# A masked product of 32-position pieces, threshold masks and row-group scores in a gated decoder on eight cores

## What was changed

*First block.* Convolution and contraction change places: for one piece of 32 positions (eight of them) and four heads at a time, PE multiplies the keys of each head, laid block-diagonally in `kbd`, with the normed x (`score`, 32 matmuls on four row tiles of 32); DVE multiplies the result by a mask of lags of the ssm kernel (`weigh`, the diagonal D having been added by POOL), 1024 to 128 elements a piece; PE multiplies by the values (`gather`, 32 matmuls on four column tiles) straight into x1's place. The values are transposed from `kbd` on PE. `lags` is 576 KB where `toe` was 2 MB, `kbd` 512 KB where `crev` was 128 KB and `pk` held another copy of the context.

*FFN.* Half b of each weight is no longer rounded: DVE makes two masks from the raw weight, `tern` = (w > s/2) and `below` = -(w < -s/2), and PE multiplies by each. So 12 up matmuls per weight instead of 8, and 18 down instead of 12. ScalarE no longer rounds, DVE clamps only half a.

*Second attention.* K is normed into a padded `kz`, each head in a 32-row group, and transposed on PE after the down projection. Both RMS norms use ScalarE's Ln and Exp (x to the power -0.5). Scores are fp32 in units of two pieces, eight matmuls on four row tiles of 32, with no hi/lo split and no masked copies. `pvT` is copied, transposed and divided in three thirds.

```diff
# SP's queue
-            sp.dma_start(crev...); load_toe(0)
             sp.dma_start(pk[:, 0:PK_FIRST], pack[:, 0:PK_FIRST]).then_inc(s_x, 16)
-            load_toe(1); load_toe(2); ... load_toe(4)
+            sp.dma_start(kbd[:, 0:KB_FIRST], kbd_in[:, 0:KB_FIRST]).then_inc(s_kbd, 16)
+            sp.dma_start(lags, toe_in).then_inc(s_toe, 16)
+            sp.dma_start(kbd[:, KB_FIRST:], kbd_in[:, KB_FIRST:]).then_inc(s_kbd2, 16)
# POOL
+            pool.wait_ge(s_toe, 16)
+            nc.gpsimd.tensor_tensor(toe[:, :, 0:SB], toe[:, :, 0:SB], diag, ALU.add).then_inc(diag_added, 1)
# DVE
+            def weigh(b):
+                nc.vector.tensor_tensor(weighed(b), scored(b), toe[:, :, 0:WIDTHS[b]], ALU.mult).then_inc(conv_weighed, 1)
+            def clamp(w):
+                dve.wait_ge(pool_units, w + 1)
+                a = wraw[w][:, half_of(w, 0)]
+                nc.vector.tensor_scalar(a, a, ROUND + 1.0, ROUND - 1.0, ALU.min, ALU.max).then_inc(clamped, 1)
+            def masks(w):
+                nc.vector.tensor_scalar(tern[w][:, b], wraw[w][:, b], scales[:, w, 1:2], None, ALU.is_gt).then_inc(mask_hi, 1)
+                nc.vector.tensor_scalar(below[w], wraw[w][:, b], scales[:, w, 2:3], -1.0, ALU.is_lt, ALU.mult).then_inc(mask_lo, 1)
# PE, first block
+            def score(i):
+                for b in range(*BATCHES[i]):
+                    for n in range(CG):
+                        rows = slice(SB * n, SB * (n + 1))
+                        last = nc.tensor.matmul(scored(b)[:, n], kbd[rows, b * P:(b + 1) * P], xc[0][rows, SB * b:D],
+                                                start=True, stop=True, tile_position=(SB * n, 0), skip_group_check=True)
+                last.then_inc(conv_scored, 1)
+            score(0)
+            pe.wait_ge(v_ready, 1)
+            score(1)
+            pe.wait_ge(s_kbd2, 16)
+            pe.wait_ge(conv_weighed, 1)
+            score(2)
+            pe.wait_ge(conv_weighed, 3)
+            turn_values(3, 7, V0_BANK)
+            turn_values(7, 8, V1_BANK).then_inc(vT_done, 1)
+            weight_sums(0)
+            pe.wait_ge(v_ready, 2)
+            for b in range(NB):
+                last = gather(b)
# ScalarE, norms of k and q
+            nc.scalar.preload_act_table_set("natural_log_exp_and_others")
+            nc.scalar.activation(nrv[1], nss[1], ACT.Ln, scale=1.0 / AD, bias=qeps).then_inc(qln_done, 1)
+            nc.scalar.activation(nry[1], nrv[1], ACT.Exp, scale=-0.5).then_inc(qrs_done, 1)
# PE, second attention
+            def scores(u):
+                c, jp = u // 2, u % 2
+                for jj in range(2):
+                    for r in range(4):
+                        rows = slice(32 * r, 32 * (r + 1))
+                        last = nc.tensor.matmul(score_banks(2 * u + r // 2)[:, r % 2, jj], keys[rows, c, 2 * jp + jj, :],
+                                                qT[rows, c, :], start=True, stop=True, tile_position=(32 * r, 0),
+                                                skip_group_check=True)
+            scores(0)
+            pe.wait_ge(exp_done, 1)
+            scores(1)
+            values(0)
+            values(1)
+            pe.wait_ge(exp_done, 3)
+            scores(2)
```

More of the change, by code:

```diff
@@ L26 @@
 CH, HD = 16, 8
[L27 to L32, removed]
+SB = 32
+NB = D // SB
+CG = P // SB
+WIDTHS = [D - SB * b for b in range(NB)]
+BATCHES = [(0, 1), (1, 3), (3, NB)]
+BATCH_BANK = (0, 4, 0)
 HID = 682
@@ L189, in build @@
         at = plan["at"]
[L190 to L193, removed]
+        kbd = place("kbd", NB * P)
+        vbd = place("vbd", NB * P)
+        lags = place("lags", CG * D + CG * SB)
+        toe = lags[:, 0:CG * D].rearrange("p (g l) -> p g l", g=CG)
+        diag = lags[:, CG * D:].rearrange("p (g l) -> p g l", g=CG)
+        weighed_s = place("weighed_s", CG * sum(WIDTHS))
         end = plan["at"]
@@ L849, in _ @@
         def _(pe):
-            def transpose_tokens(n, *banks):
-                pe.wait_ge(xc_ready, n + 1)
-                for bank in banks:
-                    for k in range(KD):
-                        last = nc.tensor.transpose(two(bank)[:, k, :], xc[n][:, k * P:(k + 1) * P], ident)
-                    last.then_inc(xcT_done, 1)
             def keep_warm(bank, count, cols=P):
@@ new lines, in _ @@
+            turn_values(3, 7, V0_BANK)
[4 more added lines that the diff above has]
+                last = gather(b)
+            last.then_inc(conv_done, 1)
+            weight_sums(1)
+            pe.wait_ge(s_wkv, 16)
+            projection(0, K_BANK).then_inc(kproj_done, 1)
+            pe.wait_ge(xc_ready, 2)
+            for k in range(KD):
+                last = nc.tensor.transpose(two(T_BANK)[:, k, :], xc[1][:, k * P:(k + 1) * P], ident)
@@ L996, in values, with turn @@
                 last.then_inc(pv_done, 1)
+            def turn(t):
+                pe.wait_ge(pvT_ready, t + 1)
+                nc.tensor.transpose(ps[:, OV_BANKS[t], 0:P], pvT[:, t * P:(t + 1) * P], ident).then_inc(ov_done, 1)
+            pe.wait_ge(keys_taken, 2)
+            pe.wait_ge(qT_dve, 1)
             scores(0)
+            pe.wait_ge(exp_done, 1)
             scores(1)
-            for p in range(PIECES_A):
-                if p + 2 < PIECES_A:
-                    scores(p + 2)
-                values(p)
@@ L1004, in _ @@
-            keep_warm(3, 2)
-            pe.wait_ge(pvT_ready, 1)
-            for t in range(VT):
-                last = nc.tensor.transpose(ov_at[:, t].rearrange("p j c -> p (j c)"), pvT[:, t * P:(t + 1) * P], ident)
-            last.then_inc(ov_done, 1)
+            values(0)
+            values(1)
+            pe.wait_ge(qT_act, 1)
+            pe.wait_ge(exp_done, 3)
+            scores(2)
+            values(2)
+            values(3)
+            pe.wait_ge(exp_done, 5)
+            scores(3)
@@ L1011, in _ @@
+            values(4)
+            values(5)
+            turn(0)
+            values(6)
+            turn(1)
+            values(7)
+            keep_warm(3, 1)
+            turn(2)
             keep_warm(3, 9)
```

684 lines of the change are left out of this document (283 added, 401 removed).

## The computation

```
x = x + tanh(g_xattn[0]) * L0_xattn(ctx, ctx, layernorm(x), ssm_kernel, D, 8)
x = x + tanh(g_ffn[0])   * L0_ffn(layernorm(x), w1, w3, w2)
x = x + tanh(g_xattn[1]) * L1_xattn(layernorm(x), ctx, Wq, Wk, Wv)
x = x + tanh(g_ffn[1])   * L1_ffn(layernorm(x), gate_w, gate_b, ...)

# L0_xattn: 16 heads of 8, 128 = channels (16 x 8), 256 = positions l
kv  = einsum('bhil,bhjl->bijhl', k, v)             # products of channels
y   = causal convolution of kv with ssm_kernel[h]  # along l
out = einsum('bijhl,bhil->bjhl', y + kv * D[h], q)

# L0_ffn: weights become -1, 0 or 1 times their mean magnitude s, HIDDEN = 682
q = clip(round(w / s), -1, 1) * s
silu(x @ w1q.T) * (x @ w3q.T) @ w2q.T

# L1_xattn: 32 heads of 8; q and k get an RMS norm per head; softmax over 128 tokens of ctx
# L1_ffn: 16 experts, the best 4 of each row weighted, and a shared expert
```

## The kernel as it stood

| | us |
|---|---|
| median of 2 runs | 90.67 (90.63 to 90.71) |
| the profiled execution, whole | 90.59 |
| its span, slowest core (core 1) | 88.8 |
| its fastest core (core 2) | 84.3 |

### Profiler output for the unedited kernel

The page is one execution under the profiler, slowest core; times in us unless marked ns, Lnnn a source line. Parts: engine busy times, 40 slices in busy tenths (PEclk is TensorE's granted clock), DMA queues, the critical chain, the costliest instruction groups (busy, mean ns, idle before and its releaser), DMA issues.

```text
span 88.8 us, 1315 instructions; the slowest of 8 cores (84.3 to 88.8 us)
## 1 busy us (share of the span) xinstructions
PE 76.9 (87%) x461; PEld 62.5 (70%) x461; DVE 43.1 (49%) x133; ACT 38.0 (43%) x83; POOL 13.4 (15%) x30
## 2 busy tenths in 40 slices
PE   5940499985999899967899999999999999999970
PEld 5840499973998789856455986667677776779850
DVE  0507229598691798789900665642404221422110
ACT  6000020588773492365687622452343433426300
POOL 7104000534860480030000020000000000000000
PEclk9997556998556999999999999999999999999999
DMA  2899999999999999999999500000000000000001
GB/s 47 178 176 210 290 334 310 300 308 348 339 320 336 337 357 333 329 334 317 365 329 342 223 4 0 0 7 0 0 0 0 0 0 0 0 0 0 7 0 59
DMA packets 3750, 15.19 MB, mean 171 GB/s; under 512 B 416, under 2 KB 928, under 8 KB 2976
## 3 DMA queue, kind: packets, MB, share of 16 engines
q1 hardware_dynamic: 3744, 15.11, 54.0%
HBM read 14.97 MB, written 0.13 MB: 170 GB/s over the span
## 4 chain that ended last, share of the span: by engine, by line
PE 73%; DMA 9%; DVE 9%; ACT 2%; issue 2%; SPq 1%; POOL 1%
PE ps L1032 23%; PE ps L1058 12%; DMA toe<-in_ssm 9%; PE ps L860 8%; PE ps L872 5%; PE ps L917 4%; PE ps L873 3%; PE ps L1048 3%; PE ps L994 2%; PE ps L985 2%; PE ps L940 2%; PE ps L881 2%; PE ps L904 2%; DVE queries L774 2%; PE ps L854 1%
## 5 line engine op out<-in xcount | busy, mean ns | idle before, releaser
L1032 PE MATMUL ps<-wpair,xr 128*128 128x352 f32 x64 | 20.2, 461 | 0.0
L1032 PEld LDWEIGHTS ps<-wpair,xr 128*128 128x128 f32 x64 | 11.6, 190 | 5.3
L860 PE MATMUL ps<-ones 128*128 128x128 f32 x82 | 13.4, 316 | 1.0 <-DVE ones L616 1.0
L860 PEld LDWEIGHTS ps<-ones 128*128 128x128 f32 x82 | 12.0, 226 | 1.2 <-DVE ones L616 1.0
L872 PE MATMUL ps<-kv,toe 128*128 128x128 f32 x32 | 8.5, 354 | 4.6 <-DMA toe<-in_ssm 4.6
L1058 PE MATMUL ps<-wpair,gt 128*128 128x256 f32 x44 | 10.8, 379 | 0.0
L1058 PEld LDWEIGHTS ps<-wpair,gt 128*128 128x128 f32 x44 | 8.2, 190 | 2.0
L872 PEld LDWEIGHTS ps<-kv,toe 128*128 128x128 f32 x32 | 6.0, 235 | 5.0 <-DMA toe<-in_ssm 4.4
L810 DVE TENSOR_TENSOR pr<-ps,s 128x352 f32<-128x352 f32 x8 | 4.2, 525 | 10.5 <-PE ps L1032 10.5
L535 ACT ACTIVATE sg<-pr,rs3sq 128x352 f32<-128x352 f32 x8 | 4.7, 589 | 8.1 <-DVE pr L810 8.1
L820 DVE TENSOR_TENSOR gg<-sg,prob 128x352 f32<-128x352 f32 x8 | 4.2, 525 | 7.1 <-ACT sg L535 6.9
(11 more groups left out here) (158 smaller groups left out, 118.1 us busy)
## 6 DMA issues: line engine op xcount, KB each, us to landing
wpair<-in_pairs SPq DMA_DIRECT2D x6, 1088.0 KB, 25.8
wpair<-in_pairs SPq DMA_DIRECT2D x2, 960.0 KB, 20.7
toe<-in_ssm SPq DMA_DIRECT2D x3, 512.0 KB, 9.6
wf<-in_w SPq DMA_DIRECT2D x4, 341.0 KB, 10.7
wf<-in_w SPq DMA_DIRECT2D x2, 384.0 KB, 11.9
ctxp<-in_wkv SPq DMA_DIRECT2D x1, 640.0 KB, 13.3
wshared<-in_shared SPq DMA_DIRECT2D x1, 608.0 KB, 32.0
toe<-in_ssm SPq DMA_DIRECT2D x2, 256.0 KB, 5.8
```

The costliest lines, as they stand in the source:

```text
L860: nc.tensor.matmul(ps[:, bank, 0:cols].rearrange("p (r n) -> p r n", n=P), ones, ones.unsqueeze(1).broadcast_to([P, cols // P, P]), start= ...
L1032: last = nc.tensor.matmul(hbank(c, w)[:, 0:HE if c == SHARED else C2], a, b, start=n == 0, stop=n == len(terms[w]) - 1)
```

## Timing with the edit

New time over old: 0.963, so faster.

The changed kernel takes 86.94 us in the median (86.14 to 88.33, 11 runs), the kernel before 90.4 (10 runs): a ratio of 0.963, interval 0.957 to 0.969. The forecast was 88.2 us, 2.7% less. Medians are over all executions; ratios and intervals leave out those that fell into a slower state of the chip. The profiled execution takes 86.74 us where that of before took 90.59, and its slowest core is core 1 again.

The account below looks back on a forecast made before the run. Core 1, the slowest, was taken as the bound through its chain of waits, 90.59 us. A -0.95, B +1.05 and C -2.5 sum to -2.4, the rest unchanged: 88.2 us, own range 86.7 to 89.7, whole range 85.6 to 92.4.

Parts of the forecast that it names:

- A, first block: Stretch up to x1 on core 1: x1 at 19.8 instead of 20.75 us, -0.95.
- without that cover x1 waits for `gather`, about 1 us: First block: gather, value transposes and w1's sums lie under the masks; without them x1 waits about 1 us.
- B, the FFN: Stretch from x1 to the end of the down projection on core 1: 14.5 against 13.43 us, +1.05.
- the same for twelve would cost 1.5; I take 1.3: FFN of core 1: half clock slowed eight up matmuls before; for twelve now, 1.3 us added to 13.2 at full clock.
- C, second attention: Stretch from the down projection to the first MoE matmuls: -2.55 + 1.15 - 1.1 = -2.5 us.
- Last exp to x3: End of the second attention: copy, transpose and division of a third remain, 1.55 instead of 2.66 us, -1.1.
- The rule that was weighed: Second attention's scores: 3.07 times for four row tiles, 0.58 a unit; stretch C about 1.1 us shorter, sum 87.1.
- R2: Rival, chance 0.13: row tiles run one after another, 1.78 a score unit; +4.4 in C, +2.2 in A, 94.8 us.
- R1: Rival, chance 0.22: half clock through scores, gather and whole FFN; 2.9 instead of 1.3 in B, 1.0 in A, 90.8 us.
- R3: Rival, chance 0.15: clean run, no low clock in FFN (-1.3), no bubble in A (-0.5), lags near 7.5 (-1), 85.4 us.
- Cores with full clock had waits like these as well: Argument against R1's 90.8 us: in the kernel before, full-clock cores also had PE waits like core 1's 4.23 us.
- core 4 had clock 1.000 throughout: Argument for R3's 85.4 us: in the kernel before, core 4 had a mean granted clock of 1.000.

Follow-up runs that it names:

- kproj_late: The changed kernel, masks kept, with only the K projection moved back between w1 and w3: 90.08 us, ratio 1.004 to the kernel before.
- before_fill: The kernel before with 16 filling matmuls where PE waits for the second piece of the Toeplitz matrix: 90.07 us, ratio 0.977.
- turns: The changed kernel with the last values ahead of the second third's transpose, no filler behind, last copy ahead of the second third's division: 87.56 us, ratio 0.961.
- fill_lags: The changed kernel with 13 filling matmuls on PE between its first and second batch of scores: 88.90 us, ratio 0.980.
- old_ffn2: The changed kernel with the FFN's weights rounded as before, without masks, and the K projection back between w1 and w3: 85.72 us, ratio 0.949.

## Review

### Why the prediction was right, and where it was off

*A, first block (-0.95, measured -1.41).* `lags` landed at 9.33 for the 9.3 taken, POOL's addition took 0.46 for 0.46, the last weighing ended at 16.22 for 16.0. The bubble was 0.84 for 0.5: the third batch of scores ran at half clock, 2.46, on core 1. The pair of masks took 1.57 (17.70 to 19.27) for 1.5. The second of a pair took 1.08 everywhere; POOL was at work beside it each time, but beside the first, at 0.57, as well, so that POOL stretched it is likely and not shown. Too large were the 0.4 of hand-overs, the inverse (0.17 for 0.3) and the bias (0.08 for 0.18): x1 came 3.12 after the last weighing, 3.8 had been counted. Mis-sized terms, not a wrong mechanism. What the prediction called cover ("without that cover x1 waits for `gather`, about 1 us") showed on four cores, where a slow `gather` outlasted it by 0.5 to 0.9 us.

*B, the FFN (+1.05, measured -0.29).* The step that failed is "the same for twelve would cost 1.5; I take 1.3", the half clock of core 1 in the FFN. The work at full clock was right in sum, 13.14 measured for 13.2, but by luck in its parts. `xl1` started 2.94 after x1 for 3.85, because POOL's to_units, put into the chain at 0.84, ran beside the masks and was done before the clamp needed it. From the end of `xl1` to the last up matmul it then took 4.32 for 3.54; the sums of w2 on PE (0.34) stand among them and were not counted. And the low stretch did not stay where the old kernel had it: no core's FFN was granted 0.5. I carried a clock over from one kernel to the other as if it belonged to the stage. It does not: with one projection moved (kproj_late) all eight FFNs had half clock, and with fillers ahead (before_fill) six had where three had before. What the clock follows stays open, as told below.

*C, second attention (-2.5, measured -2.16).* Down projection to first scores took 5.70, the forecast to the digit, but two errors cancel in it: down projection to qsq took 3.06 where 2.99 + 0.35 had been counted, and qsq to first scores 2.64 for 2.35 (Ln and Exp together 0.55 for 0.50). First scores to last exp took 6.14 for 6.5. A unit took 0.73, not 0.85; the bubbles took 0.33 to 0.41 for 0.25; and the eight exps, in pairs of 1.08, took 4.3 for the 4.9 of eight times 0.61, which is the largest of the three. Last exp to x3 is the mis-sized term, 2.02 for 1.55: I priced copy, transpose and division of the last third, and left out that PE has a transpose, two switches of tile form and a filler between the second last piece of values and the last transpose; turns took 0.26 of that back. From x3 to the MoE it then took 2.71 where 2.49 had been (52.91 - 50.42) and was taken as unchanged.

*The rule that was weighed.* The estimate from the Trainium skill, TensorE: Matmul & The Clock Gate, section Measured speedup vs the span model, was 0.58 a unit at its 3.07 times. The trace has 0.73, 2.4 times less than the 1.78 of 16 passes at 0.111 one after another, and the measurement decides. The 1.1 us that the prediction drew from the rule do not follow from its sum, which holds the 0.85 of a unit only once: by that the rule would have saved 0.3.

*R2* did not happen: a unit stayed far below 1.7. The Trainium skill, same page, section LDWEIGHTS (loading the stationary operand), spoke for it with a load time that goes by columns. But the sixteen loads of a unit took 0.57 together here, not one after another. (Its 2.57 a unit should read 2.59; nothing hangs on that.)

*R1* was the nearest rival in truth. Its half clock ran on four cores within `gather`, where masks covered half or more of its price. In kproj_late it ran in all eight FFNs, and on cores 2 and 5 from the scores or `gather` on to 25 us; its 90.08 us is near the 90.8 of R1, though the moved projection has a part in it. What made the forecast too high was for the most part the piece of R1 that had been put into the sum (1.3 of B).

Two readings of the clock behind R1 and R3 were off. "Cores with full clock had waits like these as well" is not in the rows: the longest waits of PE before x1 on cores 2, 4 and 7 were 1.17, 0.85 and 0.86 us, against 4.23 on core 1. And "core 4 had clock 1.000 throughout" is the row, not the pace. The kernel before, pairs of convolution passes on core 4 and on core 2, timelines of PE:

```profile
10.87 0.74 PE L872 MATMUL ps<-kv,toe 128*128 128x128 f32 x2
```

```profile
10.34 0.44 PE L872 MATMUL ps<-kv,toe 128*128 128x128 f32 x2
```

Core 4 kept to 0.74 until 16 us. Core 2 alone ran at 0.44 throughout, and it had x1 at 18.44, before all others. The change's new first block, with x1 at 17.04 to 19.26, was thus compared with an old one that ran in part at half pace on seven of eight cores.

*Open.* What decides the pace of `gather`. In the changed kernel the four cores at half clock had run their first 24 passes at full pace (1.42 us) and then waited 2.1 to 3.2 us for the third batch of scores; the three at full clock with waits of 0.4 to 0.9 had run them at half pace (2.1 to 2.6 us) and for that reason waited less. But core 1, with 1.42 and a wait of 4.06, was slow at once and full again for `gather`; and in fill_lags, with no such wait, seven cores had half clock. Idle time ahead of it may play a part; it isn't shown as the cause.

### What to carry to other kernels

Work out a stage at full clock and keep the clock's price apart as a case of its own: a low stretch seen in one kernel doesn't stay in its stage when the work ahead of it changes. Before a step is called hidden, ask what it hides in turn: here masks hid a slow `gather`, a projection that looked hidden went with a full clock in the FFN, and taking away either one alone lost more, or won less, than its own cost. And read a clock from the duration of like work, not from its row alone. The lowest median here (84.9 us) has the new first block and attention, and the FFN as it was.

### What the runs showed of the hardware that I had not expected

- One and the same piece of PE work, `gather`, took 2.17 us on some cores and 3.7 to 4.1 on others of one execution, at granted clocks of 1.0 and 0.5.
- Early in an execution the row of granted clock can read 1.00 over work at half pace: the same 24 passes took 2.52 us on core 0 of the changed kernel and 1.42 on core 3, and on core 0 of old_ffn2 `gather` took 4.07 under a row of 1.00.
- With the K projection moved out from under the masks (kproj_late) all eight cores had half clock in the FFN, without that none, and the kernel took 3 us more.
- Filling matmuls put into a wait can run in part at half pace (4.01 us for 2.9; 2.38 on one core, 1.80 on another) and become the wait.
- Four row tiles did in 0.73 us what would take 1.78 in sequence at the 0.111 of a full pass, in either order in the queue; two tiles did half as much in about the same time.
